# Rounding to whole numbers by a write to int8 and a copy, with another order of the programs

### What is the reference?

```python
def act_quant(x):
    scale = 127.0 / jnp.clip(jnp.max(jnp.abs(x), axis=-1, keepdims=True), 1e-05)
    return jnp.clip(jnp.round(x * scale), -128, 127) / scale

def bit_linear(x, w):
    return jnp.einsum('bsd,hd->bsh', act_quant(x), weight_quant(w))

h = bit_linear(x, w1)                       # 256 -> 1024
h = depthwise_conv1d(h.transpose(0, 2, 1), conv_w, conv_b).transpose(0, 2, 1)
h = jax.nn.silu(h)
return bit_linear(h, w2)                    # 1024 -> 256
```

### What was edited?

Tokens: VectorE multiplies by the scale and writes int8 in one instruction for each 128 tokens; ScalarE copies two such tiles to bf16 at a time; the clamp from below in the copy out of PSUM is left out. Hidden values: VectorE's product is written as int8 into the memory of `flat`, and ScalarE copies it to bf16. The subtraction on VectorE is gone. Both tables are other ones; `KEEP` holds 69 matmuls in place of 80, among them none ahead of `quant.topT 1 1` (10 before) and 3 ahead of `quant.down0 1 1` (12 before).

```diff
+        s.rounded1 = s.size[0].bitcast(I8)[:, 0:NT * C].rearrange("p (t c) -> p t c", t=NT)
+        s.rounded2 = [s.flat[j % 4][:, j // 4 * P:(j // 4 + 1) * P].bitcast(I8) for j in range(NF)]
...
 # VectorE, round_tokens(p)
                 for t in (2 * p, 2 * p + 1):
-                    m = vec.mark(nc.vector.tensor_scalar(s.y[:, t, :], x_of(s, n)[:, t, :], s.scale1[:, t:t + 1], MAGIC,
-                                                         ALU.mult, ALU.add))
-                    dve.wait_ge(*m)
-                    ins = nc.vector.tensor_scalar(s.q1[:, t, :], s.y[:, t, :], MAGIC, 127.0, ALU.subtract, ALU.min)
-                ins.then_inc(s.q1_made.sem, 1)
+                    ins = nc.vector.tensor_scalar(s.rounded1[:, t, :], x_of(s, n)[:, t, :], s.scale1[:, t:t + 1], None, ALU.mult)
+                ins.then_inc(s.q1_rounded.sem, 1)
...
 # VectorE, turned_tokens(p)
-                nc.vector.tensor_scalar(s.q1T[:, :, p * 2 * P:(p + 1) * 2 * P],
-                                        u.bank[:, 0:T // 2].bitcast(BF16).rearrange("p (k n) -> p k n", k=NC), -128.0, None,
-                                        ALU.max).then_inc(u.emptied, 1)
+                nc.vector.tensor_copy(s.q1T[:, :, p * 2 * P:(p + 1) * 2 * P],
+                                      u.bank[:, 0:T // 2].bitcast(BF16).rearrange("p (k n) -> p k n", k=NC)).then_inc(u.emptied, 1)
...
 # VectorE, hidden values
-            def finish_q(j):
-                dve.wait_ge(*s.magic_added.at(n, j))
-                nc.vector.tensor_scalar(s.q2T[:, j, :], s.hid[:, j, :], MAGIC, 127.0, ALU.subtract,
-                                        ALU.min).then_inc(s.q2_made.sem, 1)
-
             for j in range(NF):
...
-                nc.vector.tensor_tensor(s.hid[:, j, :], s.hid[:, j, :], u.bank[:, :], ALU.mult).then_inc(
+                nc.vector.tensor_tensor(s.rounded2[j], s.hid[:, j, :], u.bank[:, :], ALU.mult).then_inc(
                     u.emptied if j == NF - 1 else s.scaled_hidden.sem, 1)
-                if j >= 2:
-                    finish_q(j - 2)
-            yield "quant.qlast"
-            for j in range(NF - 2, NF):
-                finish_q(j)
+            yield "quant.back2"
...
 # ScalarE
+            for p in range(2):
+                two = slice(2 * p, 2 * p + 2)
+                yield f"quant.round{p}"
+                act.wait_ge(*s.q1_rounded.at(n, p))
+                nc.scalar.copy(s.q1[:, two, :], s.rounded1[:, two, :]).then_inc(s.q1_made.sem, 1)
...
             for j in range(NF):
                 yield f"quant.q{j}"
                 act.wait_ge(*(s.scaled_hidden.at(n, j) if j < NF - 1 else s.banks["quant", n, "row2"].read))
-                nc.scalar.activation(s.hid[:, j, :], s.hid[:, j, :], ACT.Copy, bias=MAGIC).then_inc(s.magic_added.sem, 1)
+                nc.scalar.copy(s.q2T[:, j, :], s.rounded2[j]).then_inc(s.q2_made.sem, 1)
...
 # the tables: all of TURNS and KEEP, here the entries of KEEP with the largest counts
-    "mlstm.head0 1 1": 3, "mlstm.head4 1 1": 1, "quant.turn0 1 1": 3, "quant.turn1 1 1": 1, "quant.topT 1 1": 10,
-    "quant.row2 1 1": 1, "quant.down0 1 1": 12
+    "mlstm.head5 1 1": 1, "mlstm.head6 1 1": 1, "mlstm.out0 1 1": 2, "mlstm.before2 1 1": 1,
+    "mlstm.before3 1 1": 4, "quant.row1 1 1": 2, "quant.row2 1 1": 1, "quant.down0 1 1": 3
```

More of the change, by code:

```diff
@@ L9 @@
 U8 = mybir.dt.uint8
+I8 = mybir.dt.int8
 ALU = mybir.AluOpType
@@ L37 @@
     "tensor":
[8 rows of a table removed]
-    "vector":
[10 rows of a table removed]
-    "scalar":
[7 rows of a table removed]
[8 rows of a table added]
+    "vector":
[11 rows of a table added]
+    "scalar":
[7 rows of a table added]
     "gpsimd":
-        "a7 b2 a5 b5 a5 b2 a1 b3 a4 b1 a1 b4 a2 b1 a2 b1 a1 b2 a2 b1 a2 b1 a4 b2 a1 b2 a1 b5 a4 b4 w1 b1 a1 b1 a5 b10 a2 "
-        "b2",
+        "a7 b2 a4 b1 a1 b3 a1 b1 a5 b2 a1 b2 a4 b3 a1 b2 a1 b2 a2 b4 a5 b1 a2 b2 a3 b5 a1 b2 a4 b3 w1 a1 b2 a4 b1 a1 "
+        "b10 a2 b2",
     "sync":
-        "w1 a2 w1 a1 w3 b1 w2 b1 a1 b1 w1 b1 a5 b1 a1 b1 a1 b6 a2 b1",
+        "b1 w1 b1 a1 w1 a1 w2 a1 w2 a1 w1 b2 w1 a1 b1 a6 b6 a2 b2",
 }
 KEEP = {
[8 rows of a table removed]
[10 rows of a table added]
 }
@@ L373, in stream @@
         s.compared, s.scaled_hidden = signal("size_compared", NF - 1), signal("hidden_scaled", NF - 1)
-        s.magic_added, s.q2_made = signal("magic_added", NF), signal("hidden_rounded", NF)
+        s.q1_rounded, s.q2_made = signal("tokens_to_int8", 2), signal("hidden_in_bf16", NF)
         return s
```

### What did one profiled run look like?

How to read it: one execution, slowest core, us unless ns; L and a number is a source line. 1 busy time by engine, 2 the same in 40 slices (tenths; PEclk the granted TensorE clock), 3 DMA queues, 4 the chain that set the end, 5 groups by cost and what they waited for, 6 DMA issues and landing times.

```text
span 808.1 us, 14850 instructions
## 1 busy us (share of the span) xinstructions
PE 738.1 (91%) x5976; PEld 485.7 (60%) x5976; DVE 560.4 (69%) x1405; ACT 347.2 (43%) x640; POOL 166.7 (21%) x249
## 2 busy tenths in 40 slices
PE   9999999989999978689979999999999998978494
PEld 6776565667657745557744576867656676646242
DVE  1558436575457589997899973647546569799887
ACT  3576223333144335565337634242324433485253
POOL 8711003010015030022330020011012513103300
PEclk9999999999999999999999999999999999988698
DMA  9402000000002000032000020000000000000001
GB/s 352 183 12 119 1 1 1 1 2 3 27 1 53 2 27 2 0 106 79 27 0 1 1 78 28 2 1 3 0 2 1 1 2 2 1 1 1 1 1 52
DMA packets 12739, 23.76 MB, mean 29 GB/s; under 512 B 768, under 2 KB 7040, under 8 KB 12416
## 3 DMA queue, kind: packets, MB, share of 16 engines
q1 hardware_dynamic: 12672, 22.82, 8.2%
HBM read 20.72 MB, written 2.10 MB: 28 GB/s over the span
## 4 chain that ended last, share of the span: by engine, by line
PE 73%; DVE 17%; ACT 4%; issue 2%; POOL 2%; DVEq 0%; ACTq 0%; POOLq 0%
PE bank L754 14%; PE bank L572 7%; PE bank L564 5%; PE bank L598 5%; PE bank L619 4%; PE bank L852 4%; PE bank L1104 3%; PE bank L764 3%; PE bank L740 3%; PE bank L833 2%; DVE work L1771 2%; PE bank L799 2%; PE bank L702 2%; PE bank L557 1%; PE bank L875 1%
## 5 line engine op out<-in xcount | busy, mean ns | idle before, releaser
L2160 POOL TENSOR_TENSOR rstd<-rstd,minus_half 128x2 f32<-128x2 f32 x56 | 43.1, 771 | 467.8 <-DVE rstd L1201 467.6
L754 PE MATMUL bank<-work,f0w 128*128 128x512 f16 x512 | 114.0, 379 | 0.0
L754 PEld LDWEIGHTS bank<-work,f0w 128*128 128x128 f16 x512 | 49.7, 98 | 59.5 <-issue 1.9
L1937 ACT ACTIVATE work<-bank 128x512 f16<-128x512 f32 x64 | 37.0, 596 | 83.7 <-PE bank L754 70.9
L1411 DVE SCALAR_TENSOR_TENSOR work<-bank,work 128x512 f16<-128x512 f32 x64 | 42.3, 685 | 35.3 <-ACT work L1937 35.2
L619 PE MATMUL bank<-work 128*128 128x256 f32 x208 | 50.2, 383 | 0.7 <-DVE work L1308 0.7
L1975 ACT ACTIVATE work<-bank 128x512 f32<-128x512 f32 x32 | 19.1, 596 | 72.6 <-PE bank L852 72.5
L1276 DVE TENSOR_REDUCE small<-bank 128x1 f32<-128x512 f32 (+3 forms) x32 | 18.8, 588 | 41.8 <-PE bank L600 41.7
L619 PEld LDWEIGHTS bank<-work 128*128 128x128 f32 x208 | 37.6, 190 | 6.8 <-issue 1.2
L1494 DVE TENSOR_TENSOR work<-bank,upper 128x512 f32<-128x512 f32 x32 | 22.0, 688 | 24.4 <-PE bank L852 24.3
L852 PE MATMUL bank<-work 64*128 64x128 f32 x512 | 37.2, 285 | 0.2 <-DVE work L1494 0.2
(11 more groups left out here) (307 smaller groups left out, 1698.1 us busy)
## 6 DMA issues: line engine op xcount, KB each, us to landing
work<-in_mask SPq DMA_DIRECT2D x4, 1024.0 KB, 7.0
xT<-in_xT SPq DMA_DIRECT2D x4, 512.0 KB, 4.0
ctxT<-in_ctxT SPq DMA_DIRECT2D x4, 512.0 KB, 4.7
perf_w<-in_k SPq DMA_DIRECT2D x3, 512.0 KB, 11.7
perf_w<-in_perf_w SPq DMA_DIRECT2D x1, 1536.0 KB, 6.2
x<-in_x SPq DMA_DIRECT2D x2, 512.0 KB, 11.7
ctx<-in_w SPq DMA_DIRECT2D x2, 512.0 KB, 13.8
work<-in_w SPq DMA_DIRECT2D x1, 1024.0 KB, 16.1
```

What stands on the lines that cost most here:

```text
L754: ins = nc.tensor.matmul(u.bank[:, :], f0w1[:, k, m * P:(m + 1) * P], s.h1[part][:, k, :], start=(k == 0 and part == 0), stop=(k == NF - 1 ...
L1937: nc.scalar.activation(dst[0][:, m, :], u.bank[:, :], ACT.Relu).then_inc(s.high_made.sem, 1)
L2160: nc.gpsimd.tensor_tensor(s.rstd[:, two], s.rstd[:, two], minus_half[:, 0:2], ALU.pow).then_inc(s.rstd_made.sem, 1)
```

### What were the times without the change?

| | before |
|---|---|
| median of 3 runs | 808.02 us (807.70 to 809.53) |
| span of the profiled execution | 808.1 us, 14850 instructions |
| TensorE (PE) busy | 738.1 us, 91% |
| VectorE (DVE) busy | 560.4 us, 69% |
| ScalarE (ACT) busy | 347.2 us, 43% |
| GpSimd (POOL) busy | 166.7 us, 21% |
| matmuls of line 550, whose results nobody uses | 80 of them, 25.7 us, mean 412 ns |
| ScalarE's addition of `MAGIC` (L2084), 128x512 | 32 of them, mean 627 ns |

### What was expected?

TensorE was taken as the limit over most of the span, waiting for VectorE in three stretches; gains of 4, 3 and 1.2 us sum to 8.2 us, with a few tenths possibly lost to clock: 800.0 us, between 793.0 and 806.5.

### What happened to the run time?

New time over old: 0.9968, so close to no change.

| | before | changed |
|---|---|---|
| median of 21 runs | 809.14 us (807.66 to 809.72) | 808.00 us (803.67 to 818.10) |
| ratio to before, 95% interval | | 0.9968 (0.9956 to 0.998), about 2.6 us less |
| span of the profiled execution | 808.1 us | 816.9 us |
| VectorE busy | 560.4 us | 549.4 us |
| ScalarE busy | 347.2 us | 353.1 us |

The changed kernel has no single time: its executions lie near 803.8, 807.9 and 817.3 us (eight of the 21 at the last), at mean granted clocks of 0.971, 0.965 and about 0.953. The forecast was 800.0 us (793.0 to 806.5), 1.0% less than before; the time fell by 0.3%.

A forecast was written before the change was run, and what follows sets the result against it.

The forecast's parts named there:

- The new order moves everything by an amount that can't be read from the trace: Whole span: the new order shifts all pieces by an unknown amount; no size was given.
- The product keeps its size with int8: VectorE's product for the hidden values: writing int8 was expected to cost what writing f32 does, 679 ns.
- The copy costs ScalarE what the addition did: ScalarE, hidden values: the copy stands where the addition was, so only the 8 token copies are new there.
- A token copy takes over what the two subtractions of its half took: Token rounding: each of 8 new ScalarE copies takes about as long as its half's two VectorE subtractions, 294 ns each.
- 4 us near 340 us, 3 near 735 us, 1.2 at the end: Gains where TensorE waits for VectorE: first batch's rounding, third batch's rounding, and the end from 791 us.
- The middle term: Third batch near 735 us, rounding mixed with the other stream's block: eight subtractions make 3.6 us, 3 us taken as gain.
- The end: Last products from 791 us: last copy near 797.0 us where the last subtraction was read as ending at 798.2; gain 1.2 us.
- The sum of 8.2 us: Total gain forecast from the first batch, the third batch and the end: 4, 3 and 1.2 us.
- A few tenths by a lower clock, from fewer unused matmuls near the end: Near the end: fewer unused matmuls may lower the clock and cost a few tenths of a us.
- The way to slower: TensorE waits 10 us or more in the middle of the span, and the time is 811 us: Mid-span, where TensorE is full: the new order makes it wait, giving 811 us; chance of slower 0.09.

### Why the direction was right and the size wrong

The change is 0.3% faster (808.00 us against 809.14; ratio 0.9968, 0.9956 to 0.998), where 1.0% was forecast (800.0 us, at most 806.5). The main cause is one piece in the new order of VectorE. `prep.scales`, a preparation of weights that waits for the sign matrices to arrive from HBM, was moved from behind the first eight pieces of stream a to the very front. VectorE stood until 22.40 us, TensorE was left without work for 6.38 us at 20.4 us, and the clock fell to half for the next few microseconds (0.52 from 25 to 32 us). With the preparation alone moved back, on VectorE and ScalarE, the ratio to before was 0.9904 (0.9884 to 0.9924), 7.8 us less than before and 5.2 us less than the changed kernel; in the two traces the lead was 7.5 us from the start to the end. The new order asks for the last of these matrices later as well (at 10.79 us in place of 6.77). How much of the 5.2 us is that is not shown; with the preparation moved back, the old order of the loads brought nothing more.

The steps of the forecast, one by one:

- *The new order moves everything by an amount that can't be read from the trace*, and so enters the sum as nothing. This step failed, and it is why the time lay above the range: the term was 5.2 us. That it would be a loss could have been seen. The tables show VectorE's order starting with `p1` in place of `a8 p1`, the code shows that this piece waits for loads, and in the trace of before the last of these loads is asked for at 6.77 us and lands 12.7 us later, at about 19.5 us, while VectorE's first row maximum is due at 16.1 us. A piece that waits for such a load, at the head of a program that runs in order, holds up all behind it.
- *The product keeps its size with int8.* Right: 679 ns before and after. The Trainium skill ("VectorE: DVE Perf Modes", "The perf-mode tier table") has f32 `tensor_tensor` at one element a cycle in either memory; the trace agrees in so far as neither the narrower output nor the new place changed the 679 ns.
- *The copy costs ScalarE what the addition did.* Right: 616 ns for 627.
- *A token copy takes over what the two subtractions of its half took.* Right in busy time (616 ns for 2 x 294), wrong on the path. ScalarE takes its pieces in order and had two ahead of the copy, so at the second batch TensorE started 1.88 us after VectorE's last write, where it had been 0.15 us. With the tokens alone changed, in the old order, the kernel was slower than before: ratio 1.0049 (1.0019 to 1.0078). Most of that is a low clock (0.50 from 672 to 685 us in the traced execution): four of its seven executions lie at 815.7 to 816.1 us with mean clocks of 0.969 to 0.971, three at 809.1 to 810.2 us with 0.978 to 0.980. A delay of 2.4 us at the second batch's tokens came before it.
- *4 us near 340 us, 3 near 735 us, 1.2 at the end.* In the old order the same rounding gave 2.4, 0.9 and 1.6 us there. The middle term was over-sized twice. The forecast took it from the 3.7 us that the subtractions have on the chain of waits after 640 us, but by that chain only 1.7 us of them are at the third batch and 2.0 at the end. And near 735 us the rounding shares VectorE with the other stream: its last two products come in the table only behind that stream's long steps (in the trace of before they end at 752.5 and 757.1 us), and busy time taken off in front of a wait is no time. The end was under-sized by a reading: the last subtraction ended at 798.9 us, not at 798.2. The hidden values alone gave 3.6 us (ratio 0.9956, 0.994 to 0.9973), both parts together 1.9 us (ratio 0.9977, 0.9958 to 0.9996).
- *The sum of 8.2 us.* With the preparation moved back the kernel was 7.8 us faster than before, but that is in part luck. 13.4 us of work of the subtraction's form, whose results nobody uses, put back on VectorE ahead of the products of that kernel cost 7.4 us (ratios 0.9995 and 0.9904); some of that is the place of the added work, which costs more there than the subtractions did. So in the new order the relief is worth up to 7.4 us, where the hidden values alone gave 3.6 in the old one. The same run shows that the new order with the new token rounding, without the relief and without the late start, is level with before (ratio 0.9995, 0.9972 to 1.0019): so what it loses by a lower clock it must win elsewhere, and the forecast had neither.
- *A few tenths by a lower clock, from fewer unused matmuls near the end.* Too little, and not only at the end. With the preparation moved back, the six quicker executions had a median clock of 0.969, and before about 0.977; that is about 6 us of full clock (an estimate, (0.977 - 0.969) x 809). Even an execution of 800.7 us, with the old order of the loads as well, ran 13.8 us at half clock from 273.5 us, where before has none. Whether other places for the unused matmuls would mend this was not tried.
- *The way to slower: TensorE waits 10 us or more in the middle of the span, and the time is 811 us.* No such wait came (from 265 to 325 us TensorE was busy 50.9 us, before 51.7). Eight of the 21 executions did lie near 817 us, with a mean clock near 0.953 in place of 0.965 or 0.971.

Left open: where the new order wins back what its lower clock costs, how the 5.2 us divide between the place of the preparation and the later loads, and why one execution of a kernel has the fall of the clock and another of the same kernel not.

### What carries over to other kernels?

When a change comes with a new order of the programs, read the first entries of each engine's order like code: for each piece that waits on a load or on another engine, compare its place with the time at which that wait ends in the trace of before. A saving of busy time on one engine is worth what the waits behind it allow, and a copy moved to another engine that takes its pieces in order costs the work that stands ahead of it there, not its own 0.6 us: here TensorE started 1.88 us after the last write in place of 0.15. In a kernel whose executions lie at several clock levels, compare ranks or traces of like clock before a difference of a few microseconds is believed.

### What did the runs show of the hardware?

- VectorE writes int8 at the price of f32: 679 ns for a product of 128x512 and a median of 348 ns for a scaling of 128x256, both as before.
- One program, several times: the changed kernel at 803.8, 807.9 and 817.3 us with mean clocks 0.971, 0.965 and 0.953; before, with mean clocks of 0.972 to 0.979, only between 807.7 and 809.9 us. Between the first and the last level of the changed kernel, (0.971 - 0.953) x 810 us is 14.6 us of full clock lost (an estimate), and the time differs by 13.5 us, so nearly all of the difference is the low clock. The Trainium skill ("TensorE: Matmul & The Clock Gate", "What's actually happening") describes a gate that opens with activity and has the slow state as its default; the trace agrees that the clock falls behind stretches in which TensorE had little to do (0.62 us of 7.00, then 0.52), but 3.08 us of 5.00 left it at 1.00 in one trace and 2.67 us of 4.60 were followed by 0.50 in another.
